# Conditioning products moved from the start of an attention phase to its last row, and the one-time start work reordered

### What does this kernel compute?

```python
# layer 0
xn = layer_norm(x, norm_w, norm_b)
q = (xn @ q_w + q_b).reshape(B, T, 16, 32)          # k likewise
att = einsum('bnhl,bmhl->bnmh', q, k) + (1 - mask) * -1e6
att = softmax(att, axis=2)
v = (xn @ v_w + v_b) * mask
y = einsum('bnmh,bmhl->bnhl', att, v)
e = silu(cond) @ emb_w + emb_b                      # 16 x 1024 times 1024 x 1024
scale, shift = split(e, 2)
x = x + silu(layer_norm(y) * (1 + scale) + shift) @ out_w + out_b
# layer 1: linear attention, with its own  e = silu(cond) @ W_emb + b_emb
```

### Which lines change?

The eight 1 MB pieces of the two conditioning matrices are loaded in steps 0 to 2 of the last row, into x_sb and into the buffers of weights and transposed x that this row has finished with. Each conditioning product is now two half products and a set of column products, in slots 4, 6, 8 of step 2 and 6, 8, 12 of step 3 of the last row, through the work banks; ScalarE copies the halves of the first out, VectorE those of the second, and finish_film follows in step 3, with VectorE's first sum of the probabilities moved ahead of it. In front of row 0: silu of the conditioning comes after the weights' high parts, the bias product of q goes ahead of x's transposes and that of k behind them, GpSimd makes the mask's bias in place of VectorE, w_v is split earlier, the bias product of v and the first two v tiles go between the first maxima by quarters, and row 1's x is loaded at once.

```diff
-        emb = [[part.rearrange("p c n -> p (c n)").rearrange("p (c n) -> p c n", c=2)
-                for part in (x_sb[:, :, :], probs[:, 0, :, :], probs[:, 1, :, :], last)]
-               for last in (v_sb[:, :, :], probs[:, 2, :, :])]
+        emb = [[x_sb[:, :, :].rearrange("p c n -> p (c n)").rearrange("p (c n) -> p c n", c=2)] +
+               [emb_sb[i][:, :, :] for i in (0, 3, 1)], [emb_sb[i][:, :, :] for i in (4, 2, 5, 6)]]
...
+            if last and g >= NG - 2:
+                u += [f"film{g - NG + 2}{part}" for part in "abc"]
...
-        FIRST_USES = [f"x{tt}" for tt in range(TT)] + ["q0", "k0", "q1", "k1", "m", "v0", "v1"]
+        FIRST_USES = [f"x{tt}" for tt in range(TT)] + ["q0", "k0", "q1", "k1", "v0", "v1", "m"]
...
+        FILM_TURNS = ((4, 6, 8), (6, 8, 12))
+        FIRST_V_BIAS = {1: 0, 3: 1, 5: 2, 7: 3}
+        FIRST_V = {9: ((0, 0),), 10: ((0, 1),), 11: ((0, 2),), 12: ((0, 3), (1, 0)), 13: ((1, 1),), 14: ((1, 2),), 15: ((1, 3),)}
...
             sp.wait_ge(work_full, TT)
-            load_emb(0, 0)
...
-            for part in range(4):
-                load_emb(1, part)
+            load_x(1)
             shift_rows(0, 0, FIRST_USES.index("m") + 1)
...
+                if last and g == 1:
+                    load_emb(0, 3)
...
+                if last and g == 0:
+                    sp.wait_ge(work_full, use(b, 0, "v3", last)[1] + 1)
+                    for part in range(3):
+                        load_emb(0, part)
+                if last and g == 1:
+                    for part in range(3):
+                        load_emb(1, part)
+                if last and g == 2:
+                    load_emb(1, 3)
...
+            pool.tensor_scalar(mb_full, mask_full, -1.0, 1.0, ALU.mult, ALU.add).then_inc(mb_step, 1)
...
             project("q", 1, TT + 2)
             project("k", 1, TT + 3)
-            film_products(0)
             pe.wait_ge(cols_done, 3)
+            pe.wait_ge(condT_done, 1)
             for m in range(SLOTS):
                 max_scores(0, 0, m, first=True)
-                if m == 2:
-                    pe.wait_ge(film_copied, 2)
-                    bias_product("v", y_bank)
-                if m == 8:
-                    pe.wait_ge(row_sel_done, 1)
-                    pe.wait_ge(bias_done, 2)
-                    film_columns(0)
-            n = TT + 4
+                if m in FIRST_V_BIAS:
+                    bias_quarter("v", y_bank, FIRST_V_BIAS[m])
+                for tile, kt in FIRST_V.get(m, ()):
...
+                    project_quarter("v", tile, first_v[tile], kt, kt == 0, kt == KT - 1)
+            n = FIRST_USES.index("m")
             transpose_max(0, 0, (n, n))
-            pe.wait_ge(w_split, 3)
-            project("v", 0, n + 1)
-            project("v", 1, n + 2)
             pe.wait_ge(v_bias_done, 1)
-            film_products(1)
-            pe.wait_ge(film_step, 1)
...
+                    if last and g >= NG - 2 and k in FILM_TURNS[g - NG + 2]:
+                        i = g - NG + 2
+                        part = FILM_TURNS[i].index(k)
+                        if part < 2:
+                            film_product(i, part, use(b, g, f"film{i}" + "ab"[part], last))
+                        else:
+                            pe.wait_ge(row_sel_done, 1)
+                            film_columns(i, use(b, g, f"film{i}c", last))
...
-            act.wait_ge(cond_in, DMA)
-            act.activation(cond_rows, cond_rows, ACT.Silu).then_inc(cond_act, 1)
             act.wait_ge(cols_done, 1)
             high_of_w("q")
             for tt in range(TT):
                 high_of_x(tt, tt, tt)
             high_of_w("k")
+            act.wait_ge(cond_in, DMA)
+            act.activation(cond_rows, cond_rows, ACT.Silu).then_inc(cond_act, 1)
...
-                        if type(b) is int and b == 0:
+                    if last and g == NG - 1:
+                        for half in range(2):
+                            if k == FILM_TURNS[1][half] + 1:
+                                copy_film_half(1, half, use(b, g, "film1" + "ab"[half], last))
+                        if k == FILM_TURNS[1][2] + 1:
+                            add_probs(dve, step_of(b, g), 1)
+                            add_film_bias(1, use(b, g, "film1c", last))
                             finish_film()
```

More of the change, by code:

```diff
@@ L118, in sem, with early_sb @@
             return ctx.enter_context(nc.semaphore(name))
-        w_hi = {n: sb(f"w{n}_hi", [P, KT, D], F32R) for n in "qkv"}
-        w_lo = {n: sb(f"w{n}_lo", [P, KT, D], F32R) for n in "qkv"}
+        with ExitStack() as early:
+            def early_sb(name, shape):
+                return early.enter_context(nc.sbuf_tensor(name, shape, F32R))
+            w_hi = {n: early_sb(f"w{n}_hi", [P, KT, D]) for n in "vqk"}
+            w_lo = {n: early_sb(f"w{n}_lo", [P, KT, D]) for n in "vqk"}
+            xT_hi = early_sb("xT_hi", [P, KT, T])
+        emb_sb = [sb(f"emb_sb{i}", [P, 2, TE]) for i in range(7)]
         q_stack = sb("q_stack", [P, NG, HG, T], F32R)
@@ L155, in attention_phase @@
         row_sel = sb("row_sel", [P, B])
-        film_rows = raw_bias
+        film_rows = [stage[n][:, :, :].bitcast(F32) for n in "qk"]
         film_c = sb("film_c", [P, 2, KT, B])
@@ L308, in _ @@
             load_weight("v", v_w)
+            sp.dma_start(cond_rows, cond).then_inc(cond_in, DMA)
             at = 0
@@ L340, in _ @@
             mask_rows(0, 1)
-            sp.wait_ge(work_full, TT)
-            load_emb(0, 0)
[L345 to L350, removed]
             for g in range(2):
@@ L450, in _ @@
             inverse_deviation(0)
+            pool.wait_ge(cols_made, 2)
+            pool.tensor_scalar(mb_full, mask_full, -1.0, 1.0, ALU.mult, ALU.add).then_inc(mb_step, 1)
+            pool.tensor_scalar(mb1_full, mb1_full, -1.0, 1.0, ALU.mult, ALU.add).then_inc(mb_step, 1)
+            pool.wait_ge(mb_step, 2)
+            pool.tensor_scalar(mb_full, mb_full, -BIG, None, ALU.mult).then_inc(mb_step, 1)
+            pool.tensor_scalar(mb1_full, mb1_full, -BIG, None, ALU.mult).then_inc(mb_step, 1)
+            pool.wait_ge(mb_step, 4)
+            pool.tensor_copy(mb[:, 0, :].bitcast(F32R), mb_full).then_inc(mb_step, 1)
+            pool.wait_ge(mb_step, 5)
+            pool.tensor_tensor(mb[:, 1, :].bitcast(F32R), mb_full, mb[:, 0, :], ALU.subtract).then_inc(mb_step, 1)
             for g in range(NG):
@@ L546, in sum_probs @@
                 last.then_inc(sums_full, 1)
[L548 to L555, removed]
-                pe.wait_ge(emb_in, DMA * 4 * (i + 1))
[L559 to L564, removed]
@@ L566, in film_columns, with bias_quarter, film_product @@
-            def film_columns(i):
-                pe.wait_ge(film_copied, 2 * (i + 1))
+            def bias_quarter(n, out, kt):
+                if kt == 0:
+                    pe.wait_ge(w_in[n], DMA)
+                last = pe.matmul(out[:, :], nb_rep[:, kt, :], w_raw[n][:, kt, :], start=(kt == 0), stop=(kt == KT - 1))
+                if kt == KT - 1:
+                    last.then_inc(bias_made, 1)
+            def film_product(i, half, number):
+                pe.wait_ge(emb_in, DMA * 4 * (i + 1))
+                out = take_bank(number)
+                for c in range(CT // HG):
+                    for j in range(HG):
+                        last = pe.matmul(out[DH0 * j:DH0 * (j + 1), :], condT[:, HG * c + j, :],
+                                         emb[i][2 * c + j // 2][:, j % 2, half * D:(half + 1) * D], start=(c == 0), stop=(c == CT // HG - 1))
+                last.then_inc(work_full, 1)
@@ L569, in film_columns @@
+            def film_columns(i, number):
+                pe.wait_ge(work_read, number[1])
+                out = take_bank(number)
                 for dt in range(TE // P):
-                    last = pe.matmul((exp_bank[1], sums_bank)[i][:, dt * B:(dt + 1) * B],
-                                     film_rows.rearrange("p h n -> p (h n)")[:, dt * P:(dt + 1) * P], row_sel[:, :],
+                    last = pe.matmul(out[:, dt * B:(dt + 1) * B],
+                                     film_rows[i].rearrange("p h n -> p (h n)")[:, dt * P:(dt + 1) * P], row_sel[:, :],
@@ L572, in film_columns @@
                                      start=True, stop=True)
-                last.then_inc(film_made, 1)
+                last.then_inc(work_full, 1)
             pe.wait_ge(ident_done, 1)
@@ L584, in _ @@
             last.then_inc(cols_made, 1)
[L585 to L588, removed]
+            pe.wait_ge(nb_rep_done, 1)
+            for kt in range(KT):
+                bias_quarter("q", exp_bank[0], kt)
             for tt in range(TT):
@@ L596, in project, with turn_bias @@
                     project_quarter(what, g, out, kt, kt == 0, kt == KT - 1)
[L599 to L605, removed]
+            def turn_bias(i):
                 pe.wait_ge(bias_full, i + 1)
@@ L610, in _ @@
                 last.then_inc(bias_turned, 1)
```

(119 more changed lines are left out.)

24 lines of the change are left out of this document (4 added, 20 removed).

### What did one profiled run look like?

How to read it: one execution, slowest core, us unless ns; L and a number is a source line. 1 busy time by engine, 2 the same in 40 slices (tenths; PEclk the granted TensorE clock), 3 DMA queues, 4 the chain that set the end, 5 groups by cost and what they waited for, 6 DMA issues and landing times. The chain is left out here.

```text
span 2810.7 us, 43888 instructions
## 1 busy us (share of the span) xinstructions
PE 2677.0 (95%) x13890; PEld 1947.2 (69%) x13890; DVE 1829.2 (65%) x3276; ACT 1223.1 (44%) x2040; POOL 1344.7 (48%) x598
## 2 busy tenths in 40 slices
PE   5899999999999999999999689999999999999997
PEld 3566666666656666666664478888888888888886
DVE  4666666666666665666664666676777767766673
ACT  2355555555555555555555323333333333333332
POOL 0266656666656666665666234334333333343332
PEclk9999999999999999999998799999999999999999
DMA  7556656665666566656653411111111111111100
GB/s 182 125 97 96 95 80 95 100 99 78 99 99 100 78 99 98 97 80 96 96 80 58 147 35 50 49 49 49 49 46 48 47 40 41 42 49 47 36 30 31
DMA packets 114915, 211.44 MB, mean 75 GB/s; under 512 B 12408, under 2 KB 14508, under 8 KB 114876
## 3 DMA queue, kind: packets, MB, share of 16 engines
q1 hardware_dynamic: 78012, 143.81, 22.1%
q10 hardware_dynamic: 36864, 67.13, 18.0%
HBM read 74.87 MB, written 34.18 MB: 39 GB/s over the span
## 5 line engine op out<-in xcount | busy, mean ns | idle before, releaser
L877 DVE TENSOR_REDUCE negmax<-max_bank 128x1 f32<-128x512 f32 x1024 | 681.5, 687 | 320.0 <-PE max_bank L504 318.4
L743 ACT ACTIVATE probs<-exp_bank 128x512 f32<-128x512 f32 x1024 | 586.9, 597 | 520.0 <-PE exp_bank L519 463.9
L282 POOL TENSOR_TENSOR probs_sum<-probs_sum,probs 128x2048 f32<-128x2048 f32 x126 | 581.0, 4611 | 73.6 <-ACT probs L743 69.3
L282 POOL TENSOR_TENSOR probs_sum<-probs 128x2048 f32<-128x2048 f32 x63 | 288.4, 4578 | 572.8 <-ACT probs L743 572.8
L519 PE MATMUL exp_bank<-q_stack,k_stack 100*128 100x512 f32 x1024 | 433.7, 433 | 23.7 <-ACT probs L743 23.1
L504 PE MATMUL max_bank<-k_stack,q_stack 98*128 98x512 f32 x1024 | 423.5, 418 | 23.7 <-DVE negmax L877 18.8
L519 PEld LDWEIGHTS exp_bank<-q_stack,k_stack 100*128 100x128 f32 x1024 | 194.2, 190 | 168.1 <-ACT probs L743 89.3
L504 PEld LDWEIGHTS max_bank<-k_stack,q_stack 98*128 98x128 f32 x1024 | 193.2, 190 | 144.5 <-issue 58.8
L1498 POOL TENSOR_TENSOR sT_lo<-silu,sT_hi 128x512 fp32r<-128x512 f32 x128 | 173.2, 1374 | 174.6 <-DVE sT_hi L1613 174.6
L530 PE MATMUL y_bank<-probs,v_sb 128*32 128x512 f32 x2048 | 249.9, 606 | 0.0
L1279 PE MATMUL b_work<-ident,area 128*128 128x128 f32 x1536 | 192.8, 280 | 27.7 <-DVE area L1582 14.1
(11 more groups left out here) (203 smaller groups left out, 5284.1 us busy)
## 6 DMA issues: line engine op xcount, KB each, us to landing
q_stack<-q_stage ACTq DMA_DIRECT2D x128, 256.0 KB
k_stack<-k_stage ACTq DMA_DIRECT2D x128, 256.0 KB
x_sb<-in_x SPq DMA_DIRECT2D x16, 1024.0 KB, 5.6
q_stack<-q_stage SPq DMA_DIRECT2D x64, 256.0 KB
k_stack<-k_stage SPq DMA_DIRECT2D x64, 256.0 KB
yT_scratch<-y_stage SPq DMA_DIRECT2D x64, 256.0 KB
area<-yT_scratch SPq DMA_DIRECT2D x16, 1024.0 KB, 5.0
area<-in_x SPq DMA_DIRECT2D x64, 256.0 KB, 2.8
```

Of the source, the lines that this page charges most:

```text
L282: eng.tensor_tensor(probs_sum[:, :, :], so_far, probs[:, mt, :, :], ALU.add).then_inc(probs_added, 1)
L743: act.activation(probs[:, mt, j, :], exp_bank[k % 2][:, :], ACT.Exp).then_inc(exp_done, 1)
L877: dve.tensor_reduce(negmax[:, m:m + 1], max_bank[m % 2][:, :], AXX, ALU.max, negate=True).then_inc(max_done, 1)
```

### How fast was the old version?

| | before |
|---|---|
| time, median of 3 | 2807.4 us |
| the profiled execution | 2812.55 us, span 2810.7 us |
| PE busy | 2677.0 us (95%) |
| DVE, ACT, POOL busy | 1829.2, 1223.1, 1344.7 us |
| granted TensorE clock, mean of the span | 0.983 |
| PE busy in 0 to 15 us, 15 to 40 us | 1.27, 19.85 us |
| PE busy in 86 to 110 us | 24.00 us |

### Faster or slower?

About level: a run takes 0.48% less time than it did.

The changed kernel takes 2796.88 us (median of 5 runs, 2789.59 to 2797.1) against 2807.41 us (5 runs, 2806.84 to 2808.32): a ratio of 0.9952, with a 95% interval of 0.9941 to 0.9963. It is faster, by 10.5 us (0.5%); 22 were forecast.

The account below looks back on a forecast made before the run. The prediction held that no engine bounds the kernel where the change acts: the start is a serial chain. It summed 2807.4 - 31 gained + 9 lost to 2785 us, range 2775 to 2797.

Parts of the forecast that it names:

- 31 us gained: Start and row 0: about 27 us by the steady steps, 4 more inside row 0.
- 9 lost: Last row: about 5 us for step 2's products, 2 for columns and finish_film, 2 for loads; step 3's products nearly free.
- bound by VectorE: Start, first maxima to steady steps: about 21 us with v's products between the maxima, VectorE then being the limit.
- the crowding conditioning loads: Start, before row 0's first maxima: stacked k behind the conditioning loads holds the maxima by 4.65 us.
- the first link: Head of the serial start: ScalarE begins only when the conditioning rows have landed, at 14.79 us.
- finish_film and the second columns inside row 0: Row 0: they no longer hold VectorE and TensorE, 4 us more gained.
- the products of step 2: Last row, step 2: half products lie ahead of the exponents that start GpSimd's sums, about 5 us lost.
- columns and finish_film: Last row, step 3: they delay VectorE's last sums by about 2 us.
- the products of step 3: Last row, step 3: halves lie where TensorE waits for GpSimd's three sums anyway, so nearly free.
- the term of the loads: Last row: 4 MB of loads that crowd the stacked rows cost about 2 us.
- The rival of the forecast: Late loads cost 20 us or more, start gains only 15 at clock near 0.7: about 2816 us; chance of slower 0.04.

### Why the forecast had the right sign and twice the gain

**The main cause.** The reordered and relieved start is worth 28.6 us: with the conditioning work left out of the changed kernel altogether it took 2779.04 us against 2807.67. The same work in the last row costs 17.8 us of that again, 2796.88 against 2779.04. What is left is about the measured 10.5. Against the forecast, 31 us gained and 9 lost, 2 of the missing 12 us lie in the start and 9 in the last row. That the median still lies within the stated range, 2775 to 2797 us, is luck: it does so by 0.1 us, and two of the five runs lie above it.

**The start: size right.** The forecast was 31 us gained, of which 27 at the steady steps, with first maxima at about 40 us and steady steps near 62; they came at 44.06 and 64.31 (54.67 and 89.30 before). The products' removal alone gave 9.8 us (2797.85 us with the start's old order and no products), the new order 18.8. The largest part of the new order is v's bias product and first two tiles between the first maxima: put back behind them, the kernel without products went from 2779.04 to 2788.88 us. The forecast had the stretch from the first maxima to the steady steps at 21 us, bound by VectorE; it was 20.3 (44.06 to 64.31). The bound is not borne out: VectorE was busy 15.8 us of it, TensorE 18.0.

**The start: one reason wrong.** The forecast said that stacked k, which six on-chip transfers lay out for the scores, came late because of the crowding conditioning loads. It does not: from q's high part to the first maxima 15.6 us pass in the kernel before and 14.9 in it with the conditioning products and their loads left out. The six stacking transfers of 256 KB keep the DMA engines busy by themselves: from 32 to 42 us of the kernel after they moved 132 GB/s at a full DMA share. The first maxima came 10.6 us sooner because q was ready 9.9 us sooner (29.11 us against 39.04), not because its transfer got faster.

**The start: one reason right, in the trace.** The wait for the conditioning ahead of ScalarE's first work was named as the first link. With silu of the conditioning put first again, and no products, the first maxima came 3.05 us later, and the kernel stayed 3.9 us behind up to step 2 of the last row. The time rose only 1.15 us: that step, with the same work, ran 2.3 us faster in the trace, at a higher clock; so its worth in time stays open.

**Row 0: more than forecast.** The forecast was 4 us for finish_film and the second columns inside row 0. With the products left out of the old start the lead grew by 8.2 us between the steady steps (7.4) and the last row's first step (15.6), nearly all of it within row 0; up to 5 us of this may be the profiled execution of before, which took 5 us more than its median. The stall itself is in the kernel before: one TENSOR_SCALAR of 128 x 64 took 3.13 us there and ended at 115.3 us, when GpSimd's sum ended; the timeline of the kernel before has that sum:

```profile
110.71 4.58 POOL L282 TENSOR_TENSOR probs_sum<-probs_sum,probs 128x2048 f32<-128x2048 f32 x1 [1.14 <-ACT probs L743]
```

In the last row, with GpSimd idle, two of them took 0.29 us. The Trainium skill, "GPSIMD Engine Reference", section "Specifications", says that GpSimd shares its SBUF interfaces with VectorE and contends with those of its instructions that run in a 2-port performance mode or have two SBUF inputs. These two numbers agree with such a contention; in which mode this instruction ran, no run here shows.

**The last row: the step that failed.** The forecast was 9 us lost: 5 for the products of step 2, nearly nothing for those of step 3, 2 for columns and finish_film, 2 for the loads. Measured: 17.8 us. The term that it put at nearly nothing, the products of step 3, and the term of the loads were both too small; what is left of the 8.8 us that are missing came only with loads and products together, and is the least certain.

- *The loads* cost 4.8 us by themselves (2783.81 us with loads and no products), not 2. In step 2 TensorE waits for stacked k and for the shift rows, the 8 KB that carry the row maxima, 2.86 and 2.28 us in the kernel after (1.28 and 2.27 with the loads alone), while 1 MB pieces are under way. Step 1 takes as long as without them, 21.8 us. The Trainium skill, "Trainium Kernel Development and Optimization", section "Key Constraints", says that DMAs of all issuing engines run on the same 16 DMA engines and interleave; the 8 KB of shift rows, landing in 7.6 us beside these loads and in 2.8 in the same step of the kernel before, agree.
- *The products* cost 9.1 us by themselves (2788.17 us with products and no loads), against 7 forecast. Step 2 grew by 3.2 us for two half products and a set of columns; that is not a firm number, as this step took 18.17 to 21.76 us in five kernels in which it has no conditioning work, and beside the one of these whose clock stayed at 1.00 throughout, as it did with the products, it grew by 5.5, near the forecast of 5. Step 3 was not free: it grew by 3.8 us (27.18 against 23.43), where 2 were forecast for it. Its first half product ran 3.41 us at a clock of 0.56, where 1.8 was the price for each. The forecast took GpSimd's three sums for the bound of step 3's first half, from one row in which TensorE waited for them; that wait was 0.95 us in the kernel before. It was a near tie, not a slack of the length of the sums: in the kernel after the sums end at 1523.07 us and TensorE comes to them at 1527.64.
- *Together* they cost 3.9 us more than singly, by the medians. This is not clear of noise: the five runs of the kernel after spread over 7.5 us. Two places in its trace fit it. The first half product runs at a clock of 0.5 and takes 3.13 us, in place of 1.92 with the products alone; and the last piece of the second matrix, issued at 1513.73 us behind step 2's shift rows, holds TensorE 0.86 us in step 3. That the loads are what brought the clock down is not shown, as it falls in that step in most kernels without loads too.

**The other side.** The rival of the forecast was that the late loads cost 20 us or more and the start, at a clock near 0.7, gives only 15. (Its time of 2816 us does not follow from these terms: 2807.4 - 15 + 20 is 2812, and 2819 with the 7 us of the products.) The loads' mechanism was real, at 4.8 us alone and 8.7 on top of the products. The start's was real in part: between the first maxima and the steady steps the clock rose from 0.68 to 0.79 only, but the stage shrank all the same.

### What carries over to other kernels?

Work moved off a serial start into a late stage is not free there because engines idle on average: read how long the wait is that is to hide it (here 0.95 us, for half products of 5.6 us), and take the work out of both places once to price them apart. Bulk loads put into a stage with small transfers on its critical path cost by the small ones that they delay, so look at what is issued just ahead of and behind them. Filling the gaps of a stage in which TensorE waits for another engine (v's work between the maxima, 9.8 us) gave as much as the removal of the products from the start. And before a difference of 2 or 3 us is put down to an edit, look how much the same stretch differs between kernels in which its work is the same.

### What did the runs show of the hardware that was not expected?

The clock of a step in which TensorE has gaps is not the same from one arrangement to the next. Step 2 of the last row has the same instructions in five kernels without conditioning work there, and took 18.17 to 21.76 us in them: in one the clock stayed at 1.00 throughout, in four it fell to 0.5 for 6 to 10 us. The fastest and one of the others, at 20.48 us, differ only in their start, by 3 us; in both TensorE had made the same 16 matmuls, 5.5 us of work, in the first 7 us of the step, at 1.00, and then the clock fell in one of them. With the products in the step it stayed at 1.00 too, in the one trace there is; whether the added matmuls kept it up is not shown.

Stacking transfers of 256 KB ran the DMA engines at a full share at 132 GB/s, where the 1 MB pieces reached about 400 (392 and 403 GB/s in the rows of step 2). So a stretch of the DMA row at "9" does not tell how many bytes move.
